# Both heads' queries and keys transposed together, and their score products as 64-row pairs

## What was changed

Queries and keys of both heads are transposed at once (head 0 lands in rows 0 to 63, head 1 in rows 64 to 127), and the split into high and low parts comes after the transposes, out of PSUM: ScalarE copies the high part, VectorE subtracts the low part. Each score product of 128 or 65 rows becomes 64-row products, one of each head after the other, on the two halves of the rows and into two banks. For the maximum that is one product per head, of high parts alone; for the exponential it is four per head: hi·hi, hi·lo, lo·hi, and a fourth (`pick` by `max_row`) that adds the negative maximum. `SM` and `ST` are now tiles of two banks, one per head; one maximum and one exponential take both (1024 columns), and the two banks no longer alternate. The operands `HI`, `LO` and the exponentials `PT` have two buffers by sequence. The multiplication that scales the FFN rows (`f_xs`) moves from VectorE to GpSimd after the first three rounds, and the low parts leave GpSimd. The copy of `BK` by DMA is gone. The order of the work on all engines is written anew, the loop in the middle is unrolled, and the `apart` waits are dropped.

```diff
-        q_hi = sb("q_hi", [P, NT, H, 2, HD], F32R)
-        q_lo = sb("q_lo", [P, H, NT, HD + 1], F32R)
-        k_hl = sb("k_hl", [P, NT, H, 2, HD], F32R)
-        AQ = [sb(f"AQ{h}", [P, T], F32R) for h in range(H)]
-        AK = [sb(f"AK{h}", [P, T], F32R) for h in range(H)]
-        BQ = [sb(f"BQ{h}", [HD + 1, T], F32R) for h in range(H)]
-        BK = [sb(f"BK{h}", [HD + 1, T], F32R) for h in range(H)]
+        HI = [[sb(f"hi_{n}{j}", [P, T], F32R) for j in range(2)] for n in "qk"]
+        LO = [[sb(f"lo_{n}{j}", [P, T], F32R) for j in range(2)] for n in "qk"]
+        HEAD = (slice(0, HD), slice(HD, 2 * HD))
+        neg_max = sb("neg_max", [P, NT, HD + 1], F32R)
+        max_row = sb("max_row", [P, T], F32R)
+        pick = sb("pick", [P, P], F32R)
...
-        PT = [sb(f"PT{h}", [P, NT, T]) for h in range(H)]
+        PT = [sb(f"PT{j}", [P, NT, H, T]) for j in range(2)]
...
-        SM = [pb("SM0"), pb("SM1")]
-        ST = [pb("ST0"), pb("ST1")]
-        OB = [pb("OB"), ST[0]]
+        SM = pb("SM", (P, 2, 512))
+        ST = pb("ST", (P, 2, 512))
+        OB = pb("OB")
...
+            def scaled_rows(r, o):
+                pool.wait_ge(f_inv127_ok, r - 3 + 1)
+                wait(pool, f_q_ok, r)
+                g.tensor_tensor(f_xs[:, o:o + NT, :], f_xn[:, o:o + NT, 0:E],
+                                f_inv127[:, o:o + NT].unsqueeze(2).broadcast_to([P, NT, E]), ALU.mult).then_inc(f_xs_ok, 1)
...
+            def exponentials(b, kts):
+                for kt in kts:
+                    act.wait_ge(st_ps, 2 * (NT * b + kt + 1))
+                    if kt == 0:
+                        wait(act, pv_ps, H * (b - 1))
+                    a.activation(PT[b % 2][:, kt, :, :], ST[:, :, :], ACT.Exp, scale=SCALE).then_inc(exp_ok, 1)
+
+            def high_part(b, i):
+                act.wait_ge(qkT_ps[i], b + 1)
+                wait(act, st_ps, 2 * NT * (b - 1))
+                a.activation(HI[i][b % 2][:, :], SM[:, i, :], ACT.Copy).then_inc(hi_ok[i], 1)
...
+            def row_max(b, qt):
+                dve.wait_ge(sm_ps, H * (NT * b + qt + 1))
...
+                v.tensor_reduce(neg_max[:, qt, 0:HD + 1:HD], SM[:, :, :], AX.X, ALU.max, negate=True).then_inc(max_ok, 1)
+
+            def low_part(b, i):
+                dve.wait_ge(hi_ok[i], b + 1)
+                wait(dve, st_ps, 2 * NT * (b - 1))
+                v.tensor_tensor(LO[i][b % 2][:, :], SM[:, i, :], HI[i][b % 2][:, :].bitcast(F32), ALU.subtract).then_inc(lo_ok[i], 1)
...
+            def transpose_qk(b, i):
+
+                pe.wait_ge(rope_ok[i], b + 1)
+                wait(pe, max_ok, NT * b)
+                for t in range(NT):
+                    last = t_.transpose(SM[:, i, t * P:(t + 1) * P], qk[:, i, t, :], ident[:, :])
+                last.then_inc(qkT_ps[i], 1)
+
+            def scores_for_max(b, qt):
+
+                if qt == 0:
+                    pe.wait_ge(lo_ok[0], b + 1)
+                    pe.wait_ge(lo_ok[1], b + 1)
+                else:
+                    pe.wait_ge(max_ok, NT * b + qt)
+                q, k = (HI[i][b % 2] for i in range(2))
+                for h in range(H):
+                    t_.matmul(SM[:, h, :], q[HEAD[h], qt * P:(qt + 1) * P], k[HEAD[h], :], start=True, stop=True).then_inc(sm_ps, 1)
...
+            def scores(b, kt):
+
+                (q_hi, k_hi), (q_lo, k_lo) = ((part[0][b % 2], part[1][b % 2]) for part in (HI, LO))
+                if kt == 0:
+                    pe.wait_ge(nm_ok, b + 1)
+                wait(pe, exp_ok, NT * b + kt)
+                keys = slice(kt * P, (kt + 1) * P)
+                products = ((k_hi[:, keys], q_hi), (k_lo[:, keys], q_hi), (k_hi[:, keys], q_lo), (pick[:, :], max_row))
+                for j, (stationary, moving) in enumerate(products):
+                    for h in range(H):
+                        last = t_.matmul(ST[:, h, :], stationary[HEAD[h], :], moving[HEAD[h], :], start=(j == 0), stop=(j == 3))
+                        if j == 3:
+                            last.then_inc(st_ps, 1)
...
             def step(s):
...
+                if is_seq(s - 1):
+                    values(s - 1, 0, 1)
+                    values(s - 1, 0, 2)
+                if is_seq(s):
+                    scores_for_max(s, 2)
+                if is_seq(s + 1):
+                    project_q(s + 1)
+                if is_seq(s - 1):
+                    values(s - 1, 0, 3)
+                if is_seq(s):
+                    scores_for_max(s, 3)
+                if is_seq(s + 1):
+                    project_k(s + 1)
+                if is_seq(s - 1):
+                    values(s - 1, 1, 0)
+                if is_seq(s):
+                    transpose_max(s)
+                if is_seq(s - 1):
+                    values(s - 1, 1, 1)
+                if is_seq(s + 3) or is_seq(s - 2):
+                    ffn_transpose(s + 3)
+                if is_seq(s):
+                    scores(s, 0)
+                if is_seq(s - 1):
+                    values(s - 1, 1, 2)
+                if is_seq(s + 3):
+                    ffn_product_a(s + 3)
+                if is_seq(s - 1):
                     values(s - 1, 1, 3)
...
+                if is_seq(s):
+                    scores(s, 1)
+                if is_seq(s - 2):
+                    ffn_product_e(s - 2)
+                if is_seq(s + 1):
+                    transpose_qk(s + 1, 0)
+                if is_seq(s - 1):
+                    transpose_o(s - 1)
+                if is_seq(s + 1):
+                    transpose_qk(s + 1, 1)
+                if is_seq(s):
+                    scores(s, 2)
+                if is_seq(s - 1):
+                    project_o(s - 1, (0, 1))
+                    project_o(s - 1, (2, 3))
+                if s < LAST and is_seq(s + 1):
+                    scores_for_max(s + 1, 0)
+                if is_seq(s):
+                    scores(s, 3)
+                if s < LAST and is_seq(s + 2):
+                    transpose_xn(s + 2)
+                if is_seq(s + 1):
+                    project_v(s + 1)
+                if s < LAST and is_seq(s + 1):
+                    scores_for_max(s + 1, 1)
+                if s < LAST and is_seq(s):
                     values(s, 0, 0)
```

More of the change, by code:

```diff
@@ L181, in macaron_block @@
[L181 to L186, removed]
+        a_negm_ok = sem("a_negm_ok"); a_rstd_ok = sem("a_rstd_ok"); a_shift_ok = sem("a_shift_ok"); a_xn_ok = sem("a_xn_ok")
@@ L200, in macaron_block, with is_seq, wait, slots @@
         block = ctx.enter_context(nc.Block())
-        OFFSET = {"A": 3, "L": 2, "B": 1, "C": 0, "D": -1, "E": -2}
-        FIRST, LAST = -3, NB + 1
-        LOOP = (2, NB - 3)
+        LAST = NB
         K_RHS_QT, K_RHS_SCALE, K_BASE, K_ANGLES, K_C_OUT = 8, 10, 11, 13, 14
[L209 to L254, removed]
+        def is_seq(*bs):
+            return all(0 <= b < NB for b in bs)
+        def wait(eng, which, value):
+            if value > 0:
+                eng.wait_ge(which, value)
+        def slots(r):
+            return (0 if is_seq(r) else NT), (2 * NT if is_seq(r - 5) else NT)
+        def e_before(r):
+            return min(max(r - 5, 0), NB)
+        def ffn_bank(r):
+            return OB if r < 3 else M1
         def half(tiles, j):
             return tiles[:, j * NT // 2:(j + 1) * NT // 2]
-        HALF_T, HALF_Y = (M1, M0), (M2, SM[0])
+        HALF_T, HALF_Y = (M1, M0), (M2, SM[:, 0, :])
         HALF_O = (M0, M2)
-        def slots(s):
-            return (0 if runs("A", s) else NT), (2 * NT if runs("E", s) else NT)
         def tile_of(b, t):
-            return X[:, bass.ds(b * NT + t, 1), :]
+            return X[:, b * NT + t:b * NT + t + 1, :]
         def seq(b):
-            return X[:, bass.ds(b * NT, NT), :]
+            return X[:, b * NT:(b + 1) * NT, :]
         @block.sync
@@ L289, in _ @@
                 sp.dma_start(seq(b).rearrange("p t e -> p (t e)"), x_v[b]).then_inc(x_loaded, 16)
[L291 to L305, removed]
+            for b in range(NB - 1):
+                sp.wait_ge(res_ok, b + 1)
+                sp.dma_start(out_v[b], seq(b).rearrange("p t e -> p (t e)")).then_inc(stored, 16)
             for j in range(2):
@@ new lines, in way_back @@
+            def way_back(r):
+                lo, hi = slots(r)
+                if is_seq(r):
+                    pool.wait_ge(fa_rstd_ok, r + 1)
+                if is_seq(r - 5):
+                    pool.wait_ge(fe_rstd_ok, r - 5 + 1)
+                pool.wait_ge(f_amax_ok, r + 1)
+                wait(pool, f_y_a, min(r, NB))
+                wait(pool, f_y_e, e_before(r))
+                g.tensor_tensor(f_back[:, lo:hi], f_amax[:, lo:hi], f_rstd[:, lo:hi], ALU.mult).then_inc(f_back_ok, 1)
@@ L462, in _ @@
             last.then_inc(k_pool, 1)
-            rotate(pool, g, -1, 0)
-            way_back(-2)
-            low_part(pool, g, -1, 0)
-            rstd_a(-1)
-            rstd_l(-1)
-            way_back(-1)
-            add_c_out(-1)
-            step(0)
```

(173 more changed lines are left out.)

928 lines of the change are left out of this document (345 added, 583 removed).

## What the kernel has to compute

```python
x = x + 0.5 * ffn(layernorm(x), rhs)          # int8: row scales, round(x / scale), product, scale back
q, k, v = (xn @ W + b).reshape(B, T, 2, 64)   # xn = layernorm(x)
q[..., 32:], k[..., 32:] = rope(q[..., 32:]), rope(k[..., 32:])
score = einsum('bhqd,bhkd->bhqk', q, k) / sqrt(64)
out = einsum('bhqk,bhkd->bhqd', softmax(score), v)
x = x + out @ Wo + bo
x = x + 0.5 * ffn(layernorm(x), rhs)
```

## Where the time went without the edit

| | |
|---|---|
| time, median of 3 runs | 212.85 us (212.84 to 214.31) |
| the profiled execution's own time | 214.25 us |
| its span | 212.5 us |
| TensorE matmul busy | 190.2 us (90%), x1476 |
| TensorE weight loads busy | 171.9 us (81%), x1476 |
| VectorE busy | 170.2 us (80%), x499 |
| ScalarE busy | 127.7 us (60%), x256 |
| GpSimd busy | 122.8 us (58%), x174 |
| chain that ended last | PE 62%, DVE 21%, issue 7%, DMA 2% |
| mean granted TensorE clock | 0.973 |

### One profiled run, no edit

One profiled execution on the slowest core, in us unless ns is written; L12 is line 12 of the kernel. 1 busy time (PEld: TensorE's weight loads), 2 busy tenths in 40 slices (PEclk: granted clock), 3 DMA queues, 4 the chain that ended last, 5 costly groups with the idle time before them and its releaser, 6 DMA issues.

```text
span 212.5 us, 4644 instructions
## 1 busy us (share of the span) xinstructions
PE 190.2 (90%) x1476; PEld 171.9 (81%) x1476; DVE 170.2 (80%) x499; ACT 127.7 (60%) x256; POOL 122.8 (58%) x174
## 2 busy tenths in 40 slices
PE   0284998998999999999999999999999999999862
PEld 0183986797989988898889888988898999898750
DVE  4968696998688878999899989987768765467793
ACT  2033458847757768776877687776776672565201
POOL 5277453996569538847984797487584643003141
PEclk9998599999999999999999999999999999999995
DMA  4623302000200110012001200120021003000111
GB/s 105 79 91 104 96 23 49 2 3 6 45 5 0 25 28 0 0 29 74 0 0 28 71 0 0 35 64 5 0 52 50 0 0 99 3 2 3 51 49 49
DMA packets 5185, 7.03 MB, mean 33 GB/s; under 512 B 944, under 2 KB 2224, under 8 KB 5168
## 3 DMA queue, kind: packets, MB, share of 16 engines
q1 hardware_dynamic: 5168, 6.82, 12.5%
HBM read 2.62 MB, written 2.10 MB: 22 GB/s over the span
## 4 chain that ended last, share of the span: by engine, by line
PE 62%; DVE 21%; issue 7%; DMA 2%; SPq 2%; ACT 2%; DVEq 1%; POOL 0%; ACTq 0%
PE ST L1008 10%; PE M L1015 10%; PE OB L1008 9%; PE SM L963 6%; PE ST L995 5%; PE ST L996 5%; DVE f_y L839 3%; PE M L1079 3%; DVE f_xs L804 3%; DMA X<-in_L_attn_x 2%; DVE q_lo L701 2%; DVE f_amax L794 2%; PE M L1133 2%; PE SM L1037 2%; DVE f_stats L724 2%
## 5 line engine op out<-in xcount | busy, mean ns | idle before, releaser
L701 DVE TENSOR_REDUCE q_lo<-SM 128x1 fp32r<-128x512 f32 x64 | 42.6, 686 | 15.4 <-PE SM L963 15.2
L490 ACT ACTIVATE PT<-ST 128x512 f32<-128x512 f32 x64 | 34.7, 594 | 13.5 <-PE ST L996 13.4
L1008 PEld LDWEIGHTS OB<-V,PT 128*128 128x128 f32 x256 | 31.2, 192 | 1.8 <-issue 0.6
L1008 PE MATMUL ST<-V,PT 128*128 128x66 f32 (+1 forms) x256 | 32.2, 275 | 0.5 <-ACT PT L490 0.5
L1008 PE MATMUL OB<-V,PT 128*128 128x66 f32 (+1 forms) x256 | 32.3, 274 | 0.0
L1008 PEld LDWEIGHTS ST<-V,PT 128*128 128x128 f32 x256 | 30.9, 191 | 0.9 <-ACT PT L490 0.6
L1015 PE MATMUL M<-w_qkv,xnT 128*128 128x128 f32 x192 | 30.2, 298 | 0.7 <-ACT xnT L535 0.7
L376 POOL TENSOR_TENSOR f_rstd<-f_var,half_pow 128x4 f32<-128x4 f32 x16 | 16.8, 1048 | 22.8 <-DVE f_var L732 22.6
L963 PE MATMUL SM<-AK,AQ 128*128 128x512 f32 x64 | 28.9, 459 | 0.5 <-DVE q_lo L701 0.3
L1015 PEld LDWEIGHTS M<-w_qkv,xnT 128*128 128x128 f32 x192 | 26.6, 207 | 1.6 <-ACT xnT L535 1.3
L995 PE MATMUL ST<-AQ,AK 128*128 128x512 f32 x64 | 27.6, 431 | 0.0
(11 more groups left out here) (135 smaller groups left out, 396.5 us busy)
## 6 DMA issues: line engine op xcount, KB each, us to landing
X<-in_L_attn_x SPq DMA_DIRECT2D x8, 256.0 KB, 2.6
BK<-AK SPq DMA_DIRECT2D x16, 128.0 KB, 2.2
out<-X SPq DMA_DIRECT2D x7, 256.0 KB, 2.0
out<-X SPq DMA_DIRECT2D x2, 128.0 KB, 1.8
rhs_sb<-in_L_ffn_rhs SPq DMA_DIRECT2D x1, 64.0 KB, 2.6
w_qkv<-in_L_attn_Wq SPq DMA_DIRECT2D x1, 64.0 KB, 2.2
w_qkv<-in_L_attn_Wk SPq DMA_DIRECT2D x1, 64.0 KB, 2.2
w_qkv<-in_L_attn_Wv SPq DMA_DIRECT2D x1, 64.0 KB, 2.2
```

What stands on the lines that cost most here:

```text
L490: a.activation(PT[h][:, kt, :], ST[kt % 2][:, :], ACT.Exp, scale=SCALE).then_inc(exp_ok[h], 1)
L701: v.tensor_reduce(q_lo[:, h, qt, HD:HD + 1], SM[qt % 2][:, :], AX.X, ALU.max, negate=True).then_inc(max_ok[h], 1)
L1008: last = t_.matmul(OB[h][:, qt * VW:(qt + 1) * VW], PT[h][:, kt, qt * P:(qt + 1) * P], V[:, bass.ds(b * NT + kt, 1), h, :].rearrange("p t ...
```

## On the chip

The edit cost 9.1% of the run time.

The changed kernel took 232.38 us (232.17 to 233.72), the kernel before 213.01 us in the same runs. The ratio is 1.091, with a 95% interval of 1.087 to 1.095: slower by 9%.

A forecast was written before the change was run, and what follows sets the result against it. TensorE was taken to set the steady pace with VectorE right behind; 2.0 us less a sequence gives 16 us, 197 us, then perhaps 2 us off the fill and some 3 us back: 198 us, range 188 to 215.

The forecast's parts named there:

- a steady period 2.0 us shorter: Steady part: TensorE and VectorE each lose 2.0 us a sequence, period to about 19.1 us, 16 us over eight sequences.
- a fill 2 us shorter: Way into the first scores: loses a copy by DMA and some serial copies, perhaps 2 us.
- 3 us taken back: Changes between 64-row and 128-row products, and waits on one pair of score buffers, add some 3 us.
- The pairs run at once: TensorE score products: if both halves of a pair run together, four slots fewer, 0.9 us a sequence.
- The strongest rival: Halves run one after the other: 3.7 us more, period about 23.8 us, 234 us; a real chance, slower overall 0.17.
- The work taken off: Per sequence: TensorE loses score slots and transposes, VectorE scaled rows less returning low parts; 2.0 us each.
- the cost of a change of mode: TensorE changes between 64-row and 128-row products: part of some 3 us taken back, together with score-buffer waits.

The follow-up runs named there:

- the run with the maxima back to back: Filled drain, old start order, plus first keys ahead and the first sequence's four maxima consecutive, against the changed kernel with both ends changed: 234.7 to 240.2 us, one 307.6.

## Review

### Why the prediction was wrong

The prediction said 198 us (188 to 215), from a steady period 2.0 us shorter, a fill 2 us shorter, and 3 us taken back by changes between 64-row and 128-row products and by waits on buffers. Measured were 232.4 us, for 213.0 before.

**The main cause is the price of the changes between 64-row and 128-row products on TensorE: 14.0 us of the whole time, where the prediction had set down 3 us for them and for waits together. That ate the gain of the steady part. What made the kernel slower, and not merely no faster, is a longer fill (7.3 us by the second sequence) and a drain 10.0 us longer, most of it at half clock.**

**The pairs run at once: right.** Two 64-row products of 512 columns, one of each head, start every 0.23 us, as one 128-row product did before. The strongest rival, that the halves run one after the other, was priced at 234 us, and the measured 232.4 us looks like it; the spacing refutes it. The prediction gave a slower kernel a chance of 0.17, with this rival as its strongest ground; slower came true, but for other reasons. A time that agrees with a rival's is no proof of its mechanism. The Trainium skill, "TensorEngine Tiling (Array Packing)", Key Properties, says that tiles operate independently; the spacing agrees.

**The work taken off: right in size, and not the step that failed.** The prediction took 2.0 us a sequence off VectorE and as much off TensorE. Over the five sequences from the second to the seventh, VectorE's busy time fell from 89.68 to 79.85 us, 2.0 us each. With 128-row products in the pairs' place, of the same columns and in the same order (the heads summed, so good for times alone), a sequence took 18.63 us, and 20.67 us in the kernel before (the 21.10 us of the prediction are one interval alone): the forecast 2.0 us less.

**The step that failed first: the cost of a change of mode.** The prediction gave it a share of 3 us in all. Each sequence holds seven runs of 64-row products between 128-row ones. With the pairs the sequence takes 20.50 us, without them 18.63: 1.87 us, or 0.27 us for each run of pairs. Of the forecast 2.0 us a sequence 0.17 is left. It shows in the timeline at both edges of a run: eight value products ahead of a first pair take 0.99 us, ahead of a first full product 0.87; behind a last pair the next product starts after 0.32 to 0.34 us, behind a last full product after 0.24. A run with as many products and weight loads as the pairs have, but of 128 rows and half the columns, took 18.70 us a sequence, so the count is not the cause. With dummy products in the drain and the old order at the start, which keeps the clock up, the pairs cost 14.0 us of the whole (223.4 us with them, 209.4 without). The Trainium skill, "TensorEngine Tiling (Array Packing)", Key Properties, says that a change of the tiling mode drains TensorE; the spacing at the edges agrees, with the 0.27 us a run as its price here. The other part of the 3 us, waits on the one pair of score banks, cost nothing that shows in the middle: with the same banks and waits the 128-row products reached the whole forecast 2.0 us.

**The fill: forecast 2 us shorter, measured 10.7 us longer** (first exponential at 48.7 us for 38.0), of which 7.3 us were left at the second sequence's first exponential (67.9 us for 60.6). The prediction counted the operations that go away and not the order of those that stay. The first product for a maximum came at 37.48 us for 32.94, and from there to the first exponential it took 11.2 us for 5.1. Three things lie in that stretch: the first exponential now needs the maxima of both heads, of 1.22 us each for 0.69; there is one pair of banks instead of two alternating ones, so each maximum must be read before the next product; and the new order puts FFN steps of later sequences between them. With the sines and the first FFN put back in the old order the first exponential came only 1.3 us sooner; with the first keys ahead as well the first product for a maximum was at 30.9 us and the first exponential still at 47.6; with the keys ahead and the FFN steps taken out from between the four maxima it was at 42.8. So the FFN steps hold it back by some 5 us once the keys are early; neither move was seen to gain by itself, and the second was not tried alone. How much a better fill would take off the whole time was not settled, since in the last of these the clock fell right after it, and the second sequence came later than ever. The granted clock of the fill, too, was lower than before (0.57 for 1.00 between 28 and 36 us); no run shows what that cost.

**The drain: not in the sum at all, measured 10.0 us longer.** In the last sequence's step there are no projections of a next one; the kernel before had dummy products there, and the change dropped them. In the 2 us ahead of 186 us TensorE stood idle for 0.45 us; then the granted clock fell from 1.00 to 0.50, and it stayed there for 14 us while TensorE was busy without a gap; from 210 to 220 us it was at 0.50 again. With dummy products in the gaps of the last two steps alone the clock stayed at 1.00 and the kernel took 224.1 us, 8.3 us less. It takes no pairs for such a fall: with 128-row products in their place the clock also went to 0.50 at 186 us. What is left of the longer drain, 31.5 us for 28.8, the traces explain by the order alone, which no run tested: all 64 value products (as the trace counts them) of the last sequence follow its last exponential, where before 32 did, since each exponential now covers both heads.

The fall of the clock was no fixed property of the order. With the old order put back at the start alone, the same drain, after the same idle gap, kept its clock at 1.00 in the profiled execution and, by their mean clocks and times, in two of three others; the time of 221.2 us seemed to prove a theory on the fill that the position of the first exponential refutes. With dummy products in the drain, all eight executions of the two kernels timed so, with the new order at the start and with the old, kept it by their mean clocks (0.956 to 0.979; 0.897 to 0.911 without). What tips the clock one way or the other without them stays open.

### What to carry to other kernels

Inside a run, a half-row pair cost no more here than one full product; each short run between full products cost 0.27 us at its edges, seven times a sequence. So count the runs, and not only the products. When a pipeline is written anew, cost its fill and its drain by the order of steps, and look at what keeps TensorE busy in the last steps, not only at the steady period. Judge an experiment by the place in the timeline that it should move and by the clock, not by the total: a fall of the clock moved totals by 8 to 12 us here, more than most of the edits.

### What the runs showed of the hardware that was not expected

- Seven switches into and out of 64-row products cost 1.87 us a sequence of 20.50; in the one run compared product by product 0.23 us, about half of it ahead of the first pair and most of the rest behind the last; inside a run of pairs there was no loss (0.23 us a pair, as for a full product).
- Once the granted clock was at 0.50, TensorE did not soon get it back though it was busy: 8.00 of 8 us busy at 0.50 in the drain of the changed kernel, and in the run with the maxima back to back 19.30 of 20 us. One kernel's executions took from 222.4 to 234.1 us as the clock was up or down.
